# Packed loads, V with the k projection, the split of the maxima on GpSimd, and slots in the order 0, 1, 2, 3

## The diff under test

- The weights of the q, k and v projections come as one packed tensor and one transfer (2,944 bytes in a row), x as two transfers instead of four; the three masks and a negated identity come as one tensor, and the two masks of the scores are broadcast views of it.
- V is no longer projected by itself: its 16 columns stand behind the 96 of k in the same matmul. ScalarE copies the 16 rows to the tile `vT`, and eight matmuls with the identity turn them.
- The maxima of a chain are split into three bf16 parts before the turn, by four GpSimd operations on 128x8. One bf16 matmul with the negated identity turns all three parts into 24 rows, VectorE copies them, and one transfer instead of three puts them into `qs`. The turn stands four units of the ring behind the chain's last one, instead of two. The first such transfer is issued ahead of x_own and Wo on SyncE.
- The model that makes the plan knows arrival times of the weight pieces and of q.
- The order of the slots is 0, 1, 2, 3 instead of 1, 3, 2, 0.

```diff
-ORDER = (1, 3, 2, 0)
+ORDER = (0, 1, 2, 3)
...
-            due.append((n, 2))
+            due.append((n, 4))
...
-    load, fetch = 3.4, 7.0
+    load, fetch = 3.4, 6.0
+    arrive = {("cut", k, "ACT"): 8.0 + 2.0 * k for k in range(NSTAGE)}
+    arrive.update({("ring", r): {(0, 1): 3.0, (1, 0): 7.0, (1, 1): 11.0}.get((CHAINS[n][0] // 2, CHAINS[n][1]), 0.0)
+                   for r, (kind, n, _) in enumerate(RING) if kind == "unit"})
...
-        needs = [("max", r - RB)] * (r >= RB) + [("max", LAST_UNIT[n])] * (kind == "turn")
+        needs = [("max", r - RB)] * (r >= RB) + [("split", n)] * (kind == "turn")
...
-        before = ("max", turn[n])
-        for k, engine in enumerate(("ACT", "DVE", "ACT", "DVE")):
-            add("split", ("split", n, k), engine, 0.2, before)
-            before = ("split", n, k)
+        add("split", ("split", n), "POOL", 1.6, ("max", LAST_UNIT[n]))
...
-        add("score", ("score", x), "PE", cost, *([("split", n, PARTS)] if x == first[n] else []), *[("exp", x - RB)] * (x >= RB))
+        add("score", ("score", x), "PE", cost, *([("max", turn[n])] if x == first[n] else []), *[("exp", x - RB)] * (x >= RB))
...
-    yields = {"cut": 0.5, "gate": 0.9, "tanh": 0.2, "multiply": 0.6}
+    yields = {"low": 2.0, "cut": 0.5, "gate": 0.9, "tanh": 0.2, "multiply": 0.6}
...
-                    begin = max([now[engine]] + seen)
+                    begin = max([now[engine], arrive.get(name, 0.0)] + seen)
...
                 for i in range(SPANS):
-                    for c in range(KC):
-                        cols = slice(i * KSPAN, (i + 1) * KSPAN)
-                        sp.dma_start(xt[:, c, cols], xT[:, c, cols]).then_inc(x_loaded[i], 16)
+                    sp.dma_start(xt[:, i], xT[:, i]).then_inc(x_loaded[i], 16)
...
+                def maxima_rows(n):
+
+                    j, a = CHAINS[n]
+                    sp.wait_ge(ring_free, turned(n) + 1)
+                    sp.dma_start(qs[XROWS:MROWS, a * HH:(a + 1) * HH, slot(j)], mrow[:, n, :]).then_inc(m_loaded[n], 16)
+
+                maxima_rows(0)
                 sp.dma_start(x_own[:], xo.rearrange("(j p) d -> p j d", p=P)).then_inc(late_loaded, 16)
                 sp.dma_start(wo[:], Wo.rearrange("(c p) n -> p c n", p=P)).then_inc(late_loaded, 16)
-
-                def maxima_rows(n):
-
-                    j, a = CHAINS[n]
-                    sp.wait_ge(mrow_ready, n + 1)
-                    for c in range(PARTS):
-                        sp.dma_start(qs[XROWS + c:XROWS + c + 1, a * HH:(a + 1) * HH, slot(j)],
-                                     mrow[:, n, c, :]).then_inc(m_loaded[n], 16)
-
-                maxima_rows(0)
...
-                        last = nc.tensor.matmul(k_ps[i], wk6[:, c, :], xt[:, c, i * KSPAN:(i + 1) * KSPAN],
-                                                start=(c == 0), stop=(c == KC - 1))
+                        last = nc.tensor.matmul(kv_ps[i], wqkv[:, c, D:QKV], xt[:, i, c], start=(c == 0), stop=(c == KC - 1))
                     last.then_inc(k_done, 1)
...
-                def project_v():
-                    pe.wait_ge(wv_loaded, 16)
+                def turn_v():
+                    pe.wait_ge(ident_loaded, 16)
+                    pe.wait_ge(vT_ready, SPANS)
                     pe.wait_ge(q_rest, HA)
+                    rows = slice(SROWS, SROWS + HD)
                     for kb in range(KB):
-                        for c in range(KC):
-                            last = nc.tensor.matmul(v_ps[:, kb * HD:(kb + 1) * HD], xt[:, c, kb * P:(kb + 1) * P], wv[:, c, :],
-                                                    start=(c == 0), stop=(c == KC - 1))
+                        last = nc.tensor.matmul(v_ps[:, kb * HD:(kb + 1) * HD], vT[rows, kb * P:(kb + 1) * P], ident[rows, rows],
+                                                start=True, stop=True)
                     last.then_inc(v_done, 1)
...
                     if kind == "turn":
-                        if n in COMBINED:
-                            pe.wait_ge(mx_ready, COMBINED.index(n) + 1)
-                        else:
-                            pe.wait_ge(ring_free, LAST_UNIT[n] + 1)
-                        pe.wait_ge(ident_loaded, 16)
-                        nc.tensor.transpose(bank[0:HH, 0:P], mx[:, n], ident[:]).then_inc(ring_ready, 1)
+                        pe.wait_ge(m_split, 4 * (n + 1))
+                        parts = mparts[:, n].rearrange("p c h -> p (c h)")
+                        nc.tensor.matmul(bank[0:PARTS * HH, 0:P], parts, negative, start=True, stop=True).then_inc(ring_ready, 1)
                         return
...
                     nc.scalar.copy(km[:, cols], krest[:, cols]).then_inc(km_ready, 1)
+                    nc.scalar.copy(vT[SROWS:SROWS + HD, cols], kv_ps[i][SROWS:SROWS + HD]).then_inc(vT_ready, 1)
...
-                def split(n, k):
-
-                    if k == 0:
-                        act.wait_ge(ring_free, turned(n) + 1)
-                        nc.scalar.copy(mrow[:, n, 0], mneg[:, n]).then_inc(m_high, 1)
-                    if k == 2:
-                        act.wait_ge(m_rest, n + 1)
-                        nc.scalar.copy(mrow[:, n, 1], mrest[:, n]).then_inc(m_mid, 1)
...
-                        nc.vector.tensor_scalar(mneg[:, n], bank[0:HH, 0:P], -1.0, None, ALU.mult).then_inc(ring_free, 1)
+                        nc.vector.tensor_copy(mrow[:, n, :], bank[0:PARTS * HH, 0:P]).then_inc(ring_free, 1)
                         return
...
-                def split(n, k):
-
-                    if k == 1:
-                        dve.wait_ge(m_high, n + 1)
-                        nc.vector.tensor_tensor(mrest[:, n], mneg[:, n], mrow[:, n, 0], ALU.subtract).then_inc(m_rest, 1)
-                    if k == 3:
-                        dve.wait_ge(m_mid, n + 1)
-                        nc.vector.tensor_tensor(mrow[:, n, 2], mrest[:, n], mrow[:, n, 1], ALU.subtract).then_inc(mrow_ready, 1)
...
+                def split(n):
+
+                    done = 4 * n
+                    if n in COMBINED:
+                        pool.wait_ge(mx_ready, COMBINED.index(n) + 1)
+                    else:
+                        pool.wait_ge(ring_free, LAST_UNIT[n] + 1)
+                    nc.gpsimd.tensor_copy(mparts[:, n, 0], mx[:, n]).then_inc(m_split, 1)
+                    pool.wait_ge(m_split, done + 1)
+                    nc.gpsimd.tensor_tensor(mrest[:, n], mx[:, n], mparts[:, n, 0], ALU.subtract).then_inc(m_split, 1)
+                    pool.wait_ge(m_split, done + 2)
+                    nc.gpsimd.tensor_copy(mparts[:, n, 1], mrest[:, n]).then_inc(m_split, 1)
+                    pool.wait_ge(m_split, done + 3)
+                    nc.gpsimd.tensor_tensor(mparts[:, n, 2], mrest[:, n], mparts[:, n, 1], ALU.subtract).then_inc(m_split, 1)
```

More of the change, by code:

```diff
@@ L41 @@
 BANK = 512
+QKV = D + 16 * 6 + HD
 PARTS = 3
@@ L162, in attention_plan @@
         masks = 0 if kind == "turn" else sum(k0 + keys == (2 * CHAINS[n][0] + 2) * P for _, k0, keys, _ in unit)
-        needs = [("max", r - RB)] * (r >= RB) + [("max", LAST_UNIT[n])] * (kind == "turn")
+        needs = [("max", r - RB)] * (r >= RB) + [("split", n)] * (kind == "turn")
         add("ring", ("ring", r), "PE", 0.22 + 0.06 * masks, *needs)
-        cost = 0.2 if kind == "turn" else 0.75 if n in COMBINED and r == LAST_UNIT[n] else 0.62
-        add("max", ("max", r), "DVE", cost, ("ring", r))
+        add("max", ("max", r), "DVE", 0.2 if kind == "turn" else 0.75 if n in COMBINED and r == LAST_UNIT[n] else 0.62, ("ring", r))
     for n in range(len(CHAINS)):
-        before = ("max", turn[n])
-        for k, engine in enumerate(("ACT", "DVE", "ACT", "DVE")):
-            add("split", ("split", n, k), engine, 0.2, before)
-            before = ("split", n, k)
+        add("split", ("split", n), "POOL", 1.6, ("max", LAST_UNIT[n]))
     for x, (n, kb, i) in enumerate(S_UNITS):
@@ L203, in attention_plan @@
                 if all(need in done for need in needs):
-                    late = {"split": load if name[0] == "score" else 0.0, "cut": fetch if name[0] == "cut" and name[2] == "ACT" else 0.0}
+                    late = {"max": load if name[0] == "score" else 0.0, "cut": fetch if name[0] == "cut" and name[2] == "ACT" else 0.0}
                     seen = [done[need] + wake[engine] + late.get(need[0], 0.0) for need in needs]
-                    begin = max([now[engine]] + seen)
+                    begin = max([now[engine], arrive.get(name, 0.0)] + seen)
                     options.append((begin + yields.get(kind, 0.0), rank.index(kind), kind, begin))
@@ L246, with block_program @@
 nth = lambda j: ORDER.index(j) + 1
-def block_program(nc, xT, xo, Wq, Wk6, Wv, Wo, gateT, guT, dT, sim, ident_d, iota_d, rankw_d, kab_d, krow_d, qrow_d,
-                  maskM_d, maskT1_d, maskT2_d, sel_d, out_d):
+def block_program(nc, xT, xo, Wqkv, Wo, gateT, guT, dT, sim, ident_d, iota_d, rankw_d, kab_d, krow_d, qrow_d,
```

(91 more changed lines are left out.)

## What the kernel has to compute

```python
q = (x @ Wq).reshape(B, T, 16, 16).transpose(0, 2, 1, 3)
k, v = x @ Wk, x @ Wv
attn = jnp.einsum('bhqd,bkd->bhqk', q, k) * 16 ** -0.5
attn = jnp.where(causal, -jnp.inf, attn)
out = jnp.einsum('bhqk,bkd->bhqd', softmax(attn), v)
x = layernorm(x + out.transpose(0, 2, 1, 3).reshape(B, T, 256) @ Wo)
# 32 experts, top 8; the last 4 of a token may be moved to a similar one of its first 4
for e in range(32):
    g, u = split(x @ Wgu[e].T)
    y += (silu(g) * u) @ Wd[e].T * combine[:, e]
x = layernorm(x + y)
```

## Where the time went without the edit

| what | before |
|---|---|
| median of 3 runs | 254.03 us (253.71 to 254.31) |
| the profiled execution, its own time | 255.1 us |
| span of the profiled (slowest) core | 252.4 us |
| spans of all cores | 248.0 to 252.4 us |
| PE / DVE / ACT / POOL busy | 86% / 64% / 42% / 30% of the span |
| mean granted TensorE clock, by core | 0.924 to 0.937 |

### One profiled run, no edit

One profiled execution on the slowest core, in us unless ns is written; L12 is line 12 of the kernel. 1 busy time (PEld: TensorE's weight loads), 2 busy tenths in 40 slices (PEclk: granted clock), 3 DMA queues, 4 the chain that ended last, 5 costly groups with the idle time before them and its releaser, 6 DMA issues.

```text
span 252.4 us, 5601 instructions; the slowest of 8 cores (248.0 to 252.4 us)
## 1 busy us (share of the span) xinstructions
PE 217.8 (86%) x1648; PEld 149.2 (59%) x1648; DVE 162.3 (64%) x323; ACT 106.4 (42%) x210; POOL 74.5 (30%) x64
## 2 busy tenths in 40 slices
PE   0499825999899999899979998999699999999990
PEld 0465101243444354544769976887477888999990
DVE  0058649688799986120454595698836636799855
ACT  0161131567475666688431442454122233554410
POOL 0402284073552000000000050985403432453302
PEclk9998555599999999999997999999979999999996
DMA  5573998223300000230000012053400000220002
GB/s 92 161 121 94 217 191 282 67 65 78 112 4 2 3 5 1 62 130 4 4 0 3 0 38 89 1 139 113 125 1 0 3 1 0 65 62 3 0 1 83
DMA packets 11387, 15.29 MB, mean 61 GB/s; under 512 B 3253, under 2 KB 8373, under 8 KB 11360
## 3 DMA queue, kind: packets, MB, share of 16 engines
q1 hardware_dynamic: 8416, 9.16, 13.9%
q0 software_dynamic: 1872, 5.33, 8.6%
q10 hardware_dynamic: 1072, 0.44, 0.7%
HBM read 13.79 MB, written 0.52 MB: 57 GB/s over the span
## 4 chain that ended last, share of the span: by engine, by line
PE 65%; DMA 10%; issue 8%; DVE 8%; SPq 4%; ACT 2%; POOL 1%; DVEq 0%; POOLq 0%; ACTq 0%
PE ring L623 18%; PE scored L623 16%; PE pv L553 9%; PE scored L531 6%; PE ring L504 5%; DMA stage<-in_guT 3%; DMA wk<-in_Wk 3%; DMA qs<-mrow 3%; SPq L428 2%; DVE mrow L863 1%; PE misc L592 1%; PE pv L652 1%; PE misc L652 1%; SPq L437 1%; DMA qs<-qp 1%
## 5 line engine op out<-in xcount | busy, mean ns | idle before, releaser
L623 PE MATMUL scored<-xr,wg 128*128 128x512 f32 (+1 forms) x270 | 57.0, 364 | 0.5 <-issue 0.5
L850 DVE TENSOR_REDUCE mx<-ring 128x1 f32<-128x512 f32 (+1 forms) x80 | 51.9, 680 | 6.8 <-PE ring L508 3.9
L721 ACT ACTIVATE pr<-scored 128x512 f32<-128x512 f32 x72 | 40.5, 598 | 25.9 <-PE scored L531 14.8
L623 PEld LDWEIGHTS scored<-xr,wg 128*128 128x128 f32 x270 | 45.3, 198 | 7.3 <-issue 1.0
L504 PE MATMUL ring<-ks,qs 104*128 104x512 bf16 (+1 forms) x96 | 34.8, 396 | 9.4 <-DVE mx L850 8.2
L623 PE MATMUL ring<-wd,hr 128*128 128x256 f32 x288 | 39.7, 295 | 0.0
L1098 POOL TENSOR_TENSOR wg<-stage,wg 128x768 fp32r<-128x768 f32 x16 | 29.1, 1829 | 34.6 <-ACT wg L784 34.6
L623 PEld LDWEIGHTS ring<-wd,hr 128*128 128x128 f32 x288 | 37.5, 191 | 0.5
L1003 DVE SCALAR_TENSOR_TENSOR ga<-th,scored 128x512 f32<-128x512 f32 (+1 forms) x30 | 17.3, 575 | 21.5 <-ACT th L770 21.4
L553 PE MATMUL pv<-pr,vs 128*32 128x128 f32 x576 | 28.4, 288 | 0.4 <-ACT pr L721 0.3
L776 ACT CAST hr<-hf 128x512 fp32r<-128x512 f32 x24 | 14.9, 621 | 32.7 <-DVE hf L1017 25.4
(11 more groups left out here) (159 smaller groups left out, 239.5 us busy)
## 6 DMA issues: line engine op xcount, KB each, us to landing
stage<-in_guT POOLq DMA_DIRECT2D x8, 384.0 KB, 6.1
stage<-in_guT SPq DMA_DIRECT2D x8, 384.0 KB, 3.8
stage<-in_dT SPq DMA_DIRECT2D x5, 384.0 KB, 3.2
qs<-qp SPq DMA_DIRECT2D x24, 64.0 KB, 2.6
stage<-in_dT POOLq DMA_DIRECT2D x3, 384.0 KB, 3.4
xt<-in_xT SPq DMA_DIRECT2D x4, 256.0 KB, 7.1
sel<-in_sel POOLq DMA_DIRECT2D x1, 576.0 KB, 12.0
x_own<-in_xo SPq DMA_DIRECT2D x1, 512.0 KB, 10.9
```

The costliest lines, as they stand in the source:

```text
L623: last = nc.tensor.matmul(dst, lhs(a, c), rhs(b, c), start=(first and i == 0), stop=(stop and i == len(pairs) - 1))
L721: nc.scalar.activation(pr[x % NPR][:], scored[x % RB][:], ACT.Exp, scale=SCALE).then_inc(exp_done, 1)
L850: nc.vector.tensor_reduce(dst, bank[:, 0:len(unit) * keys].rearrange("p (n k) -> p n k", k=keys), AX.X, ALU.max).then_inc(ring_free, 1)
```

## On the chip

Faster: a run takes 3.2% less time than it did.

The changed kernel takes 246.0 us (245.84 and 246.12) against 254.03 us: ratio 0.9684, 95% interval 0.9653 to 0.9714. The profiled execution took 245.84 us; its slowest core spans 243.8 us.

A forecast was written before the change was run, and what follows sets the result against it. The prediction took a delay before the first score, then TensorE, to bound the kernel. Terms -11 + 3.7 + 2 - 2.5 - 1 gave about -9 us from 254.03: 245.0 us, range 238.5 to 251.5.

The forecast's parts named there:

- The split behind the weight cuts: Start, ScalarE: three weight cuts waiting for transfers (first 8.33 us) precede the first split of maxima, which starts at 34.35.
- forecast 11 us earlier, at 32 to 33: Start: row of maxima goes out near 29.5, after q's loads are issued; first score at 32 to 33 instead of 43.84.
- The V projection ran while q was still loading, so it adds little: Start, TensorE: dropping V's own projection saves little, as it ran during q's loads; no size given.
- the 3.7 us that the missing reductions were to give back: After the first score: about 6 reductions the kernel before had already done return, 0.62 us each, costing 3.7 us.
- The 2 us for scores of the next chain behind x_own, Wo and the small loads: After the first score: the next chain's scores wait behind these loads on SyncE, costing perhaps 2 us.
- The order of the slots, which had a place in the sum: Start: slot 0 first, its chain needing 4 reductions instead of 8; part of the 11 us, not priced by itself.
- The packed loads: Loads of the kernel: packing them gives back about 1 us.
- The 2 to 3 us for VectorE's subtractions beside GpSimd: VectorE: fewer 8x128 subtractions beside GpSimd, one of which takes 1.81 us, give back 2 to 3 us.
- The experts' stage stays: Experts' stage: its time was taken to stay unchanged.
- strongest rival, splits behind GpSimd's cuts and a bare last chain: Splits wait behind GpSimd's cuts, slot 3's 15 last scores run alone: over 12 us, 257 us; chance of slower 0.10.

## Looking back

### Why the prediction was right in sum and wrong in its terms

The forecast was 245.0 us (238.5 to 251.5) and the kernel took 246.0, faster as expected. The main cause of the gain is the earlier first score: 36.44 us after the start instead of 42.69, mean of the eight cores, which is 6.25 of the 8.5 us between the mean spans. From the first score to the first expert product both kernels take the same 79 us (78.95 and 78.83), so what the start gains reaches the end.

- **The split behind the weight cuts was a true cause, but only two fifths of the start's gain.** With the arrival times alone added to the plan of the old kernel, ScalarE split the maxima 5 us earlier on the slowest core, the first score came 2.6 us earlier over the cores (40.10), and the ratio to before was 0.9896. About half came from a line to which the forecast gave no price: the first row of maxima is issued ahead of x_own and Wo instead of behind them. With that line alone put back in the changed kernel, the first score was 3.1 us later (39.52) and the time 250.0 us.
- **The first score was forecast 11 us earlier, at 32 to 33; it came 6.2 us earlier.** This is the term that was mis-sized. The forecast took the issue of the row to be near 29.5, when the loads of q have been issued, and some 3 us from there to the score. The row was issued at 31.53 and took 4.92 us from issue to score. With the 576 KB of sel, a load that only the experts' stage needs, issued late it took 4.0 us on every core, and with V projected by itself it was issued at 29.09 and took 7.91. So the row arrived near 37 us whether it was issued at 29 or at 31, which fits transfers ahead of it that had to drain first.
- **"The V projection ran while q was still loading, so it adds little" held for the time and missed what the turn costs.** The new turn of V waits 4.04 us for ScalarE's copy and takes 3.56 us ahead of the first reduction, which comes 3.7 us later than before (25.74 instead of 21.99). With the projection put back the reductions began 3.3 us earlier and the kernel took 248.2 us, no faster than with the turn. That it came out longer at all is not clear of noise (its ratio's interval, 0.9662 to 0.9848, holds the changed kernel's 0.9684), and 1.0 us of it is a longer experts' stage with more drops of the clock.
- **Of the 3.7 us that the missing reductions were to give back, 1.4 showed, and other parts of the change paid for them.** By the first score 14 or 15 reductions have begun on the cores of the changed kernel, and 19 to 21 on those of the kernel before. With the order 1, 3, 2, 0 alone put back in the changed kernel 19 have, and the stretch from the first score to the first expert product takes 77.43 us instead of 78.83. The kernel before, in that same order, needs 78.95, so the other parts together gain 1.5 us there; which of them does it is not shown. In the 79 us behind each core's own first score TensorE is busy 75.5 us before and 77.2 after (means), at a granted clock of 0.96 to 0.98 in both, so it stands idle less. The windows view (window, length, PE, PEld, DVE, ACT and POOL busy, granted clock, DMA share, GB/s) shows the same for 45 to 90 us, the slowest core before first, then the slowest core after; the lower clock before is that of the first 5 us, when its scores had just begun (0.50).

```profile
45.00:90.00 45.00, 42.82 (x426) 17.81 (x425) 38.60 (x73) 28.04 (x56) 15.43 (x12) 0.94 0.17 47
```

```profile
45.00:90.00 45.00, 44.50 (x465) 20.64 (x462) 40.16 (x79) 29.84 (x56) 23.93 (x33) 1.00 0.23 65
```

- **The 2 us for scores of the next chain behind x_own, Wo and the small loads did not show.** On the slowest core the second row was ready at 35.65 and issued at 39.96, behind these loads, but TensorE had other work: on every core it was busy 19.7 of the first 20 us behind the first score.
- **The order of the slots, which had a place in the sum, is worth nothing that the runs can tell:** ratio 0.9696 with the old order, 0.9684 with the new one.
- **The packed loads were put at 1 us and gave nothing that the runs can tell:** the first matmul starts at 8.66 instead of 8.90, mean of the cores, but between 8.65 and 8.97 in the other runs with packed loads and at 8.89 and 8.96 in those without. The changed kernel with the row put back behind x_own and Wo and the old kernel with the new arrivals and the new order differ in the split on GpSimd, the single transfer of the row, the packed loads, V from the k projection and the rest of the new plan; their first expert products are 1.7 us apart (118.66 and 120.34), and that is all that these parts are seen to be worth together. The 2 to 3 us for VectorE's subtractions beside GpSimd were not tried by themselves; whatever they gave is part of this 1.7.
- **"The experts' stage stays" missed by 2.1 us, and nearly all of that is the clock.** From the first expert product to the end the kernels take 128.27 and 126.15 us. In this stage the granted clock drops to 0.50 for a short stretch once or twice on every core before, twelve times on the eight cores; after, it does so three times, and five cores have none. Added up over rows of 2 us (one minus the granted clock, times the length), the clock costs an estimated 2.56 us before and 0.65 after, mean of the cores, which is 1.9 of the 2.1 us. The cores after without such a drop take 125.4 to 125.9 us for the stage, those with one 126.8 to 127.1. Each of these drops comes within 3 us of the end of a wait of TensorE for VectorE (1.4 to 2.2 us, between the end of attention and the routing of the tokens), but the cores without a drop have such waits too, and what decides between them is open. So this part of the gain can't be credited to any one part of the change.

So the total came out near the forecast by luck, because its errors cancelled. At the start 12 us were forecast, the packed loads included, and 6.25 came; behind the first score the terms added up to a loss of 3.2 us (3.7 and 2, less 2.5), and the stretch to the first expert product was 0.1 us shorter; and a stage that was held to be fixed gave 2.1. The forecast's strongest rival, splits behind GpSimd's cuts and a bare last chain, did not come about: the first split ran at 29.93, ahead of GpSimd's first cut at 33.98, and TensorE was busy 14.30 and 14.39 us of 15 in the stretches from 90 and from 105 us.

### What to carry to other kernels

When a plan puts a compute step behind a step that waits for a transfer on the same in-order engine, move it ahead, and then look at what it feeds: here it brought the issue of the next transfer 4.6 us forward, and that transfer, 6 KB behind bulk, took back 2.0 of them. A small transfer that starts the next stage goes out ahead of bulk that is needed late; here one line moved is worth 3.1 us of first score. Cut kernels at the same few events on every core and compare the differences: that showed at once that the 79 us behind the first score were the same. Equal lengths can hide opposite changes, though, and a stage that differs may differ by its clock alone: look at both before you credit the change.

### What the runs showed of the hardware

- The 6 KB row of maxima took 4.0 us from its issue to the first score with little queued ahead (3.97 to 4.03 on eight cores), and up to 9.7 us behind other transfers. The windows view gives the share of the DMA engines as 1.04 from 30 to 35 us on the slowest core after, and 1.12 in the next 5 us. Where the row took 3.97 us, with sel issued late, it was 0.11 from 34 to 36 us, right behind the issue at 33.82.
- 768 KB ahead of the row on SyncE's own queue cost 3.1 us of first score (1.5 in the later issue, 1.6 in the transfer), and 576 KB on GpSimd's queue 0.8. The Trainium skill, page "DMA: Bandwidth & Descriptors", section "Queues, rings and completion order", says that each DMA engine goes round between the queues that have work and takes up what lies in one queue in order. These two numbers agree with it, though they do not prove it.
- TensorE's granted clock was 0.50, its 1.2 GHz level, from 25 to 45 us in the slowest core before, with TensorE busy 0.98 us of the 5 from 30 us on and 2.08 of the next 5. It still was 0.50 from 45 to 50 us, when the scores kept TensorE busy all the time, and back near 1.00, 2.4 GHz, in the next two stretches of 5 us (0.98 and 1.00). In the changed kernel it was 0.50 from 25 to 30 and again from 35 to 40 us (busy 5.00 and 3.60 us of 5), 0.86 from 40 to 45, with TensorE busy all the time, and 1.00 from 45 us on. So here the earlier first score also brought the full clock earlier.
- In the experts' stage a short drop of the granted clock to 0.50 went with 1.3 us more of stage: 127.0 us on the three cores of the changed kernel that had one, 125.7 on the five that had none (means). TensorE had waited 2.14 or 2.15 us for VectorE shortly before each of the three drops, and 2.14 to 2.16 us at the same step on the five cores without one.
